# Local attention on one core: values of the preceding window stacked over all partitions, and a new order of the stages

### Which function is being tuned?

```python
HEADS, DIM_HEAD, WINDOW, DEPTH = 16, 64, 32, 6      # x: (4, 512, 128) float32
...
bk2, bv2 = (look(bk), look(bv))                      # [window before, own window]
sim = jnp.einsum('bhwie,bhwje->bhwij', bq, bk2) * QK_SCALE
sim = jnp.where(mask, -jnp.finfo(sim.dtype).max, sim)
attn = jax.nn.softmax(sim, -1)
out = jnp.einsum('bhwij,bhwje->bhwie', attn, bv2)
...
for i in range(DEPTH):
    x = attn_layer(shift_tokens(x), Wqkv[i], q_scale[i], k_scale[i], Wo[i]) + x
    x = ffn_layer(shift_tokens(x), ln_g[i], ln_b[i], W1[i], b1[i], W2[i], b2[i]) + x
```

### What was edited?

The probabilities of the preceding window go to all four partition groups of `pE`, one group for each of the four heads that share an output bank half, block-diagonal on zeros set once; a new buffer `vE` gets the preceding tile's last 32 value rows of four heads, stacked over the 128 partitions. Both are filled by SyncE transfers, four each a tile. `weigh_edge` then makes four products over 128 partitions and 128 columns. The stages of every engine stand in a new order with other lags (`LAST` 13 for 14).

```diff
@@ buffers
-        pE = sb("pE", [P, H, WIN])
+        pE = sb("pE", [P, 2, 2, QW, WIN])
+        vE = sb("vE", [P, 2, 2, DH])
@@ SyncE, step
                     if v == 0:
-                        sp.wait_ge(pT_zero, 1)
+                        sp.wait_ge(pT_zero, 2)
                     sp.wait_ge(pd_set, 2 * (v + 1))
                     if v >= 1:
                         sp.wait_ge(weighed, 4 * v)
                     for w in range(QW):
                         for before in range(2):
-                            q = (w - before) % QW
-                            dst = pE[q * WIN:(q + 1) * WIN, :, :] if q > w else pT[q * WIN:(q + 1) * WIN, w, :, :]
-                            sp.dma_start(dst, pd[w * WIN:(w + 1) * WIN, 1 - before, :, :]).then_inc(pT_in, 16)
+                            if w - before >= 0:
+                                sp.dma_start(pT[(w - before) * WIN:(w - before + 1) * WIN, w, :, :],
+                                             pd[w * WIN:(w + 1) * WIN, 1 - before, :, :]).then_inc(pT_in, 16)
+                    if v % UN:
+
+                        heads = pd[0:WIN, 0, :, :].rearrange("p (a b k) i -> p a b k i", a=2, b=2)
+                        for k in range(QW):
+                            sp.dma_start(pE[k * WIN:(k + 1) * WIN, :, :, k, :], heads[:, :, :, k, :]).then_inc(pE_in, 16)
+
+                def stack_v(v):
+
+
+                    if v % UN:
+                        sp.wait_ge(v_copied, 2 * v)
+                        sp.wait_ge(weighed, 4 * v)
+                        vals = vb[P - WIN:P, v % UN - 1, :].rearrange("p (b k a d) -> p b k a d", b=2, k=QW, a=2)
+                        for k in range(QW):
+                            sp.dma_start(vE[k * WIN:(k + 1) * WIN, :, :, :], vals[:, :, k, :, :]).then_inc(vE_in, 16)
...
-                do_tile(6, spread_p)
                 do_tile(0, stage_tile)
-                do_tile(6, next_wqkv)
...
+                do_tile(4, stack_v)
+                do_tile(4, spread_p)
+                do_tile(4, next_wqkv)
...
@@ ScalarE, step (the whole list is put in another order; the lines that the text speaks of)
-                do(at, 5, exps)
...
+                do(at, 3, exps)
...
@@ TensorE, step
                 def weigh_edge(v):
                     if v.u == 0:
                         return
-                    wait(pe, pT_in, v, 16 * 2 * QW, 16 * 2 * QW)
+                    pe.wait_ge(pE_in, v.g * (16 * QW * (UN - 1)) + 16 * QW * v.u)
+                    pe.wait_ge(vE_in, v.g * (16 * QW * (UN - 1)) + 16 * QW * v.u)
                     wait(pe, oT_set, v.back(1), 2, 2)
-                    for hq in range(4):
-                        for i in range(4):
-                            last = weigh_half(v, i, hq, True, True)
-                            if hq == 3:
-                                last.then_inc(edge_done, 1)
+                    for i in range(4):
+                        par, b = i % 2, i // 2
+                        out_ = O[b][64 * par:64 * par + 64, :].rearrange("p (k t) -> p k t", k=QW)[:, :, 0:WIN]
+                        pe.matmul(out_, vE[:, b, par, :], pE[:, par, b, :, :], start=True, stop=True,
+                                  skip_group_check=True).then_inc(edge_done, 1)
...
-                do_row(at, 12, ffn_out, 1)
-                do_row(at, 9, out_proj, 1)
-                do_row(at, 10, turn_xn)
-                do(at, 3, turn, 3)
-                do(at, 3, project_v, 0)
-                do_row(at, 12, ffn_out, 2)
-                do_row(at, 11, ffn_gate, 2)
-                do_row(at, 9, out_proj, 2)
-                do_row(at, 10, ffn_gate, 0)
-                do_row(at, 9, out_proj, 3)
-                do(at, 3, project_v, 1)
                 do(at, 0, project_qk, 0)
-                do_row(at, 9, turn_back)
                 do(at, 3, score, 0)
                 do(at, 0, project_qk, 1)
-                do(at, 5, weigh_edge)
+                do_row(at, 9, turn_xn)
+                do_row(at, 8, out_proj, 0)
+                do_row(at, 10, ffn_gate, 1)
+                do_row(at, 11, ffn_out, 0)
+                do(at, 3, score, 1)
                 do(at, 0, project_qk, 2)
-                do(at, 5, weigh)
                 do(at, 0, project_qk, 3)
-                do(at, 3, score, 1)
-                do_row(at, 10, ffn_in, 0)
+                do_row(at, 8, out_proj, 1)
+                do_row(at, 8, out_proj, 2)
+                do(at, 4, weigh_edge)
+                do_row(at, 8, out_proj, 3)
+                do(at, 4, weigh)
                 do(at, 2, turn, 0)
-                do_row(at, 11, ffn_out, 0)
+                do_row(at, 10, ffn_in, 1)
+                do_row(at, 8, turn_back)
                 do_row(at, 11, ffn_in, 2)
-                do_row(at, 10, ffn_gate, 1)
-                do_row(at, 8, out_proj, 0)
+                do_row(at, 9, ffn_gate, 0)
                 do(at, 2, turn, 1)
                 do(at, 2, turn, 2)
-                do_row(at, 10, ffn_in, 1)
+                do_row(at, 11, ffn_out, 1)
+                do_row(at, 9, ffn_in, 0)
+                do_row(at, 10, ffn_gate, 2)
+                do(at, 2, turn, 3)
+                do(at, 2, project_v, 0)
+                do_row(at, 11, ffn_out, 2)
+                do(at, 2, project_v, 1)
@@ VectorE, step (turn_p also waits for pE_in of the tile before; the list is put in another order, cut here)
...
-                do(at, 4, sum_exp)
...
-                do(at, 4, invert_sum)
...
-                do(at, 4, turn_p, 0)
-                do(at, 1, invert_root)
-                do(at, 4, turn_p, 1)
...
+                do(at, 4, turn_p, 1)
...
+                do(at, 3, sum_exp)
...
+                do(at, 3, invert_sum)
...
+                do(at, 3, turn_p, 0)
...
@@ GpSimd
             pool.memset(pT[:, :, :, :], 0.0).then_inc(pT_zero, 1)
+            pool.memset(pE[:, :, :, :, :], 0.0).then_inc(pT_zero, 1)
...
-                do(at, 2, refine_norms)
-                do(at, 2, over_norm, 0)
+                do_row(at, 9, invert_deviation)
                 do(at, 2, over_norm, 1)
                 do(at, 1, add_parts, 1)
-                do_row(at, 9, invert_deviation)
-                do(at, 4, probabilities)
+                do(at, 1, refine_norms)
                 do(at, 0, add_parts, 0)
+                do(at, 3, probabilities)
+                do(at, 1, over_norm, 0)
```

More of the change, by code:

```diff
@@ L196, in build @@
         pT_in = sem("pT_in")
+        pE_in, vE_in = sem("pE_in"), sem("vE_in")
         edge_done = sem("edge_done")
@@ L228, in row @@
             return at.g % B
-        LAST = 14
+        LAST = 13
         def run(eng, step):
@@ L366, in do_tile @@
                         stage(n - lag)
-                do_tile(6, spread_p)
                 do_tile(0, stage_tile)
-                do_tile(6, next_wqkv)
-                do_tile(11, next_wo)
-                do_tile(14, next_w1)
-                do_tile(14, next_w2)
+                do_tile(4, stack_v)
+                do_tile(4, spread_p)
+                do_tile(4, next_wqkv)
+                do_tile(9, next_wo)
+                do_tile(13, next_w1)
+                do_tile(13, next_w2)
             for n in range(G * UN + LAST):
@@ L469, in copy_v @@
                     act.copy(vb[:, n.u, c * 512:(c + 1) * 512], X[c][:, :]).then_inc(v_copied, 1)
-                do(at, 5, exps)
[L472 to L485, removed]
+                do_row(at, 10, gelu, 0)
                 do(at, 3, copy_v, 1)
-                do_row(at, 11, gelu, 2)
+                do(at, 5, copy_weighed, 1)
                 do(at, 0, square, 0)
+                do(at, 0, square, 1)
+                do_row(at, 10, gelu, 1)
+                do(at, 1, take_root)
+                do_row(at, 9, scale_xn)
+                do(at, 0, square, 2)
+                do(at, 0, square, 3)
+                do(at, 3, exps)
+                do(at, 2, copy_turned, 0)
+                do(at, 4, copy_weighed, 0)
+                do(at, 2, copy_turned, 1)
+                do(at, 2, copy_turned, 2)
+                do(at, 2, copy_turned, 3)
+                do(at, 2, copy_v, 0)
+                do_row(at, 10, gelu, 2)
             run(act, step)
@@ L590, in score @@
                     last.then_inc(scored, 1)
[L593 to L602, removed]
                 def weigh_edge(v):
@@ L606, in weigh_edge, with weigh_half @@
                         return
-                    wait(pe, pT_in, v, 16 * 2 * QW, 16 * 2 * QW)
+                    pe.wait_ge(pE_in, v.g * (16 * QW * (UN - 1)) + 16 * QW * v.u)
+                    pe.wait_ge(vE_in, v.g * (16 * QW * (UN - 1)) + 16 * QW * v.u)
                     wait(pe, oT_set, v.back(1), 2, 2)
-                    for hq in range(4):
-                        for i in range(4):
-                            last = weigh_half(v, i, hq, True, True)
-                            if hq == 3:
-                                last.then_inc(edge_done, 1)
+                    for i in range(4):
```

(59 more changed lines are left out.)

### Where does the old version spend its time?

The page is one execution under the profiler, slowest core; times in us unless marked ns, Lnnn a source line. Parts: engine busy times, 40 slices in busy tenths (PEclk is TensorE's granted clock), DMA queues, the critical chain, the costliest instruction groups (busy, mean ns, idle before and its releaser), DMA issues.

```text
span 1893.5 us, 56758 instructions
## 1 busy us (share of the span) xinstructions
PE 1718.3 (91%) x21700; PEld 1008.3 (53%) x21700; DVE 1434.1 (76%) x2549; ACT 1106.9 (58%) x1675; POOL 1132.4 (60%) x931
## 2 busy tenths in 40 slices
PE   4689999999999999999999999999999999999975
PEld 3245555555555555555555555555555555555543
DVE  5577886877878778878878787878888777778642
ACT  1365665656656656657656566566566565565531
POOL 5476665656666666666666666667567565656520
PEclk8699998999999999999999999999999999999887
DMA  3012111112211111221111211112121111211111
GB/s 108 6 30 49 45 45 27 39 27 57 56 49 33 34 39 45 66 49 28 39 38 45 59 49 36 28 39 52 52 57 37 29 40 38 50 27 39 35 26 31
DMA packets 72291, 79.49 MB, mean 42 GB/s; under 512 B 16254, under 2 KB 41980, under 8 KB 72060
## 3 DMA queue, kind: packets, MB, share of 16 engines
q1 hardware_dynamic: 72060, 75.91, 16.3%
HBM read 18.18 MB, written 1.05 MB: 10 GB/s over the span
## 4 chain that ended last, share of the span: by engine, by line
PE 63%; DVE 11%; SPq 9%; issue 8%; DMA 5%; ACT 2%; POOL 1%; DVEq 1%; POOLq 0%; ACTq 0%
PE px L554 15%; PE po L602 15%; SPq L337 9%; PE pm L634 8%; PE ps L586 6%; PE px L568 5%; PE px L574 4%; DMA pT<-pd 4%; PE pm L676 3%; PE pm L668 3%; DVE pd L796 2%; DVE t L847 2%; PE pm L659 2%; PE ps L582 1%; ACT sq L426 1%
## 5 line engine op out<-in xcount | busy, mean ns | idle before, releaser
L996 POOL TENSOR_TENSOR t<-t 128x1024 f32<-128x1024 f32 x192 | 453.2, 2360 | 20.2 <-DVE t L847 20.2
L554 PE MATMUL px<-wqkv,xstage 128*128 (+1 forms) x768 | 437.9, 654 | 22.2 <-DVE t L847 15.7
L832 DVE TENSOR_TENSOR t<-px,tab 128x512 f32<-128x512 f32 x384 | 263.8, 687 | 239.7 <-ACT sq L426 214.0
L1024 POOL TENSOR_TENSOR ex<-ex,rsum 128x1024 f32<-128x1024 f32 x96 | 182.6, 1903 | 388.0 <-DVE rsum L858 388.0
L1003 POOL TENSOR_TENSOR qkr<-t,rn 128x1024 f32<-128x1024 f32 x192 | 361.0, 1901 | 85.7 <-PE px L568 79.9
L426 ACT ACTIVATE sq<-px 128x512 f32<-128x512 f32 x384 | 226.6, 591 | 144.7 <-PE px L554 141.7
L847 DVE TENSOR_TENSOR t<-px,tab 128x512 f32<-128x512 f32 x384 | 261.2, 680 | 0.0
L586 PEld LDWEIGHTS ps<-kT,qT 64*32 64x32 f32 x12288 | 179.7, 107 | 113.3 <-issue 113.3
L568 PEld LDWEIGHTS px<-ident,qkr 128*128 128x128 f32 x1536 | 177.5, 142 | 109.9 <-issue 71.2
L602 PEld LDWEIGHTS po<-pT,vb 128*64 128x64 f32 x3072 | 189.9, 151 | 77.6 <-issue 77.2
L568 PE MATMUL px<-ident,qkr 128*128 128x128 f32 x1536 | 224.4, 279 | 7.5 <-DVE t L847 6.2
(11 more groups left out here) (124 smaller groups left out, 2144.7 us busy)
## 6 DMA issues: line engine op xcount, KB each, us to landing
pT<-pd SPq DMA_DIRECT2D x672, 64.0 KB, 2.0
wqkv<-in_L_ffn_Wqkv_dram SPq DMA_DIRECT2D x36, 256.0 KB, 3.0
xstage<-xst SPq DMA_DIRECT2D x96, 64.0 KB, 1.9
pE<-pd SPq DMA_DIRECT2D x96, 64.0 KB, 2.0
wo<-in_L_ffn_Wo_dram SPq DMA_DIRECT2D x6, 512.0 KB, 4.2
w<-in_L_ffn_W_dram SPq DMA_DIRECT2D x6, 341.0 KB, 3.5
x<-in_x_dram SPq DMA_DIRECT2D x4, 256.0 KB, 3.8
out_dram<-x SPq DMA_DIRECT2D x4, 256.0 KB, 2.6
```

Of the source, the lines that this page charges most:

```text
L554: pe.matmul(X[c % 2][:, :], xstage[:, p.u, :], w, start=True, stop=True).then_inc(qk_done, 1)
L832: dve.tensor_tensor(t1[:, r.u % 2, cs].rearrange("p (h d) -> p h d", d=DH), src, tb[:, c // 2, :].unsqueeze(1).to_broadcast([P, HP, DH]), ...
L996: pool.tensor_tensor(t1[:, n.u % 2, ks], t1[:, n.u % 2, ks], t2[:, ks], ALU.add)\
```

### What were the times without the change?

| | |
|---|---|
| median of 3 runs | 1906.18 us (1902.84 to 1915.95) |
| profiled execution | 1895.3 us, its span 1893.5 us |
| TensorE busy | 1718.3 us, 91% of the span |
| VectorE, GpSimd, ScalarE busy | 1434.1, 1132.4, 1106.9 us (76%, 60%, 58%) |
| granted TensorE clock, mean | 0.956 |
| tiles, steps in the steady part | 96, about 19.7 us each (1893.5 / 96) |

### What did the forecast say?

TensorE was taken to bound the kernel, busy 1718.3 of 1893.5 us. The forecast was 1906 less 46 us of TensorE work, with later landing and new order cancelling: 1860 us, range 1805 to 1920 us.

### Faster or slower?

The kernel now needs 7.1% more time.

The changed kernel is slower. Its median is 2046.75 us (2035.7 to 2052.64, 4 runs) against 1909.6 us for the kernel before on the same chip: a ratio of 1.071, 95% interval 1.065 to 1.078. The profiled execution has a span of 2033.9 us and a mean granted TensorE clock of 0.923, against 0.956.

The account below looks back on a forecast made before the run.

Parts of the forecast that it names:

- TensorE loses 46 us of work, which comes off the end: Preceding-window products: 86.5 us of records give way to 40 us, so TensorE loses about 46 us if nothing else grows.
- The last data land 1.8 us later: Between turned probabilities and preceding-window products: eleven issues instead of eight, about 0.59 us each; data land some 1.8 us later.
- I let the later landing and the new order cancel: Before the preceding-window products: later transfers and the new program order (lag 4 for 5) offset, wide margin each way.
- The strongest way to slower: Queue stays on the chain: 38 tiles wait 1.8 us more, 1928 us; all 72, 1990 us; slower by over 1%: 0.13.

### Why was the prediction wrong?

The forecast was 1860 us, in a range of 1805 to 1920: TensorE bounds the kernel, 46 us of its work go, and later landings and the new order cancel. The measured time is 2046.75 us, 137 us above the kernel before.

The main cause is the queue of transfers that SyncE issues between the turned probabilities and the preceding-window products: eleven issues in a row instead of eight, at 0.6 us each. TensorE's wait in front of the products grew with it from 65 to 154 us. With three of the four new probability transfers left out the changed kernel took 1920.8 us, 126 us less; with all of them kept and issued from ScalarE's queue it took 1894.9 us, 152 us less. The other way round, three idle transfers added to the kernel before, for which its products wait too, took it from 1908.0 to 2149.8 us.

- *"TensorE loses 46 us of work, which comes off the end."* The work did fall, from 86.5 to 55.2 us, 31 us; the new products were sized at 70 ns a record and took 96 ns (130 of the 576 records began at half clock). It did not come off the end, since the products stand behind a wait: they end when the data land plus their own time.
- *"The last data land 1.8 us later."* Right in kind and size: in the median of the 72 tiles 9.2 us from turn to products where it was 7.2.
- *"I let the later landing and the new order cancel."* This is the step that failed. The order is no gain to set against the landing: alone, with the old products, it took 1939.8 us, 28 us more than the kernel before. And the later landing is paid: the wait in front of the products grew by 89 us. The wait in the profile of before, 38 tiles and 65 us, was read as a stall now and then with slack between; it marks a loop (weighing, TensorE's next products, turn of the next tile, issues, landing, next weighing) that closes once a tile. In the old order the delay is paid in full: with the new products and transfers there TensorE waits 70 times at 72 tiles, 206 us in all, which is 2.0 us a tile more than before, and the kernel takes 2085.0 us. In the new order it is 1.2 us a tile, and which path closes there is not shown.
- *The strongest way to slower was named*, 1.8 us at 38 tiles or at all 72, with 1990 us as its far end. It was the right mechanism, held too unlikely and sized too small. The term that it lacked is the clock: with 52 waits of 3.0 us on average, part of the work that follows is granted 1.2 instead of 2.4 GHz. In the changed kernel that is about 313 us at half clock for 167 before, and the remaining TensorE work took 55 us more; with the three idle transfers the wait grew by 138 us and the span by 266.

With ScalarE's queue the changed kernel is 0.6% faster than the kernel before (interval 0.4 to 0.9%). Beside the old products in the same new order, 1939.8 us, that is 45 us, about the saving that was forecast; but one issue fewer than eight is on SyncE there, so it is not shown how much of it is the products. What they would give in the old order with a short queue is open: the run for it put the issues where they held up ScalarE's copies, and took 2221.4 us.

### What carries over to other kernels?

When a product on the busiest engine begins at the landing of a transfer, count the issues in a row on that queue before counting the products: each can cost its issue time once a tile, even if the engine waits in only half of the tiles, when the path closes on itself from tile to tile (in the old order here, three more issues cost 1.9 us of wait at each of 72 tiles, where 38 had waited). Follow the chain of waits once round, from the product back to the previous tile's product, before giving any delay away to slack. Before splitting transfers over two queues, look at what stands behind them in the second issuing engine's program: in the new order four issues on ScalarE took 152 us off, in the old order they held up ScalarE's copies and the kernel took 2221.4 us.

### What did the runs show of the hardware?

- Issues on one queue are not all equally long. The median of the changed kernel's 288 probability issues (`pE`) is 0.61 us, but 26 of them take over 1.2 us (the longest 2.07 us), so the four of a tile took 2.6 to 4.0 us, in the median 3.0, where four times 0.6 us would be 2.4.
- 128-byte and 512-byte pieces inside the core cost less than their number: on SyncE's queue the packets went from 72,060 to 131,964, the bytes from 75.9 to 83.8 MB, and the packets' time from 16.3% of a span of 1893.5 us to 17.6% of 2033.9 us, on the mean of the 16 DMA engines. Landings took 1.8 to 2.0 us, as for the 2 KB pieces.
- A wait can cost more than its own length: in the run with three idle transfers, 138 us more of idle time before the products went with 128 us more elsewhere, nearly all of it longer TensorE work, with about 466 us at half clock for 167 before.
